# Zero matmuls between the steps of a looped recurrence, left out

### What is the reference?

```python
def step(h, inp):
    ni_t, fi_t = inp
    g = jax.nn.sigmoid(h @ Whf.T + bhf + fi_t)
    h_next = h + g * (jnp.tanh(ni_t) - h)
    return (h_next, h_next)
...
for i in range(2):
    h = lru_layer(h, lWi[i], lWif[i], lWhf[i], lbhf[i], l_init_hidden[i])
y = lru_cell_pointwise(h, xn, gWi, gWif, gWhf, gbhf)
...
x = x + _L0_attn_a_ref(_layernorm(x), ...)      # recurrences
x = x + _L0_ffn_ref(_layernorm(x), L0_ffn_weight)
x = x + _L0_attn_b_ref(_layernorm(x), ...)      # attention
x = x + _L0_ffn_ref(_layernorm(x), L0_ffn_weight)
```

### Which lines change?

In turns 7 to 33, the 24 of the loop and the three with recurrence steps that follow it, no zero matmul is issued. In turns 0 to 6 their number stays as it was. WARM sums to 61 a turn, so 27 x 61 = 1,647 matmuls go.

```diff
--- before.py
+++ after.py
@@ -968,7 +968,7 @@
                 for t in range(TC):
                     if ii < SCAN_TURNS:
                         scan_tensor(pe, i, p, ii, t)
-                        keep_warm(pe, p, max(WARM[t], 5) if ii < FRONT else max(WARM[t], 2) if ii < FIRST else WARM[t])
+                        keep_warm(pe, p, max(WARM[t], 5) if ii < FRONT else max(WARM[t], 2) if ii < FIRST else 0)
                     if ii + 1 < CHUNKS and t == 23:
                         norm_tensor(pe, i + 1, ii + 1)
                     if ii + 1 < SCAN_TURNS:
```

### What did one profiled run look like?

The page is one execution under the profiler, slowest core; times in us unless marked ns, Lnnn a source line. Parts: engine busy times, 40 slices in busy tenths (PEclk is TensorE's granted clock), DMA queues, the critical chain, the costliest instruction groups (busy, mean ns, idle before and its releaser), DMA issues.

```text
span 1811.2 us, 84477 instructions
## 1 busy us (share of the span) xinstructions
PE 1568.8 (87%) x34571; PEld 998.8 (55%) x34571; DVE 1392.4 (77%) x5167; ACT 663.6 (37%) x2698; POOL 636.9 (35%) x804
## 2 busy tenths in 40 slices
PE   1899988989988898899878889989888899989885
PEld 1575555555555555566545555555555555655543
DVE  3654577888878888788868888788888888888865
ACT  0122334444333443343334344333343443434351
POOL 0000244433324444233344443234444333333453
PEclk9897798899988888898989999788999999898896
DMA  4000000000000000000000000000000000000000
GB/s 102 2 3 2 3 3 4 5 4 5 5 5 5 5 5 4 5 5 5 4 6 5 5 4 5 6 4 5 5 5 6 3 5 5 5 4 4 4 4 5
DMA packets 11291, 12.38 MB, mean 7 GB/s; under 512 B 2306, under 2 KB 10626, under 8 KB 10756
## 3 DMA queue, kind: packets, MB, share of 16 engines
q1 hardware_dynamic: 10884, 6.72, 1.6%
HBM read 4.61 MB, written 2.10 MB: 4 GB/s over the span
## 4 chain that ended last, share of the span: by engine, by line
PE 55%; DVE 20%; issue 14%; ACT 9%; SPq 1%; DVEq 1%; DMA 1%; POOL 0%; POOLq 0%; ACTq 0%
PE Z L266 13%; PE Z L257 9%; DVE HH L290 5%; PE RG L655 5%; PE RG L666 5%; ACT VE L506 4%; PE OB L808 2%; PE FR L473 2%; PE OB L750 2%; PE FR L515 2%; DVE A L740 2%; DVE EF L279 2%; PE FR L499 2%; ACT TH L272 2%; ACT SR L791 1%
## 5 line engine op out<-in xcount | busy, mean ns | idle before, releaser
L272 ACT ACTIVATE TH<-Z 128x8 f32<-128x8 f32 (+1 forms) x1088 | 192.7, 177 | 1036.4 <-PE Z L257 1028.3
L290 DVE TENSOR_TENSOR_SCAN HH<-TH,EF 128x16 f32<-128x16 f32 (+1 forms) x1088 | 265.7, 244 | 317.6 <-ACT TH L272 311.6
L257 PEld LDWEIGHTS Z<-HH,W 128*32 128x32 f32 x16384 | 282.8, 117 | 401.1 <-DVE HH L290 246.8
L266 PE MATMUL Z<-zeros 128*128 128x256 bf16 x2439 | 484.1, 291 | 0.0
L257 PE MATMUL Z<-HH,W 128*32 128x4 f32 x16384 | 338.1, 180 | 79.1 <-DVE HH L290 61.5
L277 DVE SCALAR_TENSOR_TENSOR EF<-HH,NH 128x8 f32<-128x8 f32 (+1 forms) x1088 | 323.9, 298 | 42.6 <-ACT NH L397 5.4
L713 POOL TENSOR_TENSOR ST<-ST,DT 32x432 f32<-32x432 f32 (+1 forms) x256 | 240.5, 940 | 32.5 <-DVE DT L698 9.0
L266 PEld LDWEIGHTS Z<-zeros 128*128 128x128 bf16 x2439 | 189.8, 99 | 29.7
L666 PE MATMUL RG<-QG,KP 128*32 128x512 f32 x1280 | 201.6, 707 | 0.0
L279 DVE SCALAR_TENSOR_TENSOR EF<-HH,NH 128x8 f32<-128x8 f32 (+1 forms) x1088 | 178.0, 164 | 0.0
L315 POOL TENSOR_TENSOR sm<-sm,C 128x1 f32<-128x1 f32 x32 | 17.5, 548 | 421.2 <-DVE sm L311 421.2
(11 more groups left out here) (183 smaller groups left out, 2330.4 us busy)
## 6 DMA issues: line engine op xcount, KB each, us to landing
X<-in_x SPq DMA_DIRECT2D x4, 512.0 KB, 10.9
out<-x SPq DMA_DIRECT2D x128, 16.0 KB
W<-in_mats SPq DMA_DIRECT2D x1, 1856.0 KB, 9.6
C<-in_consts SPq DMA_DIRECT2D x1, 525.0 KB, 5.5
G<-in_gamma_rows SPq DMA_DIRECT2D x1, 64.0 KB, 8.1
ROWS<-in_rows SPq DMA_DIRECT2D x2, 3.5 KB
COLS<-in_cols SPq DMA_DIRECT2D x1, 6.0 KB, 6.6
```

The costliest lines, as they stand in the source:

```text
L257: mm = nc.tensor.matmul(Z[p][m:m + 32, 8 * t + 4 * lay:8 * t + 4 * lay + 4], w[f"r{lay + 1}"][:, m:m + 32], prev[:, 4 * lay:4 * lay + 4], ...
L266: nc.tensor.matmul(Z[1 - p][:, 256:512], zeros[:, 0:128], zeros[:], start=False, stop=False, skip_group_check=True)
L272: nc.scalar.activation(TH[t % 2][:, cols, 1], Z[p][:, 8 * t + cols.start:8 * t + cols.stop], ACT.Tanh, scale=0.5).then_inc(S("th"), 1)
L290: v.tensor_tensor_scan(out=flat(HH[p][:, t + 1, cols, :]), data0=flat(TH[t % 2][:, cols, :]), data1=flat(EF[t % 2][:, cols, :]), initial=0 ...
```

### How fast was the old version?

| What | Value |
|---|---|
| Times of three runs, median | 1803.25 us (1801.67 to 1815.42) |
| Span of the profiled execution | 1811.2 us |
| TensorE matmuls busy | 1568.8 us (87%) |
| VectorE busy | 1392.4 us (77%) |
| ScalarE, GpSimd busy | 663.6 us (37%), 636.9 us (35%) |
| Zero matmuls, all | 2,439, busy 484.1 us |
| Zero matmuls that start from 500 to 1500 us | 1,166, so at 61 a turn a turn takes about 52 us |
| Granted TensorE clock, 500 to 1500 us | 0.88 to 0.94 in stretches of 200 us |

### Faster or slower?

Change in run time: +1.2%.

The kernel after takes 1831.06 us (median of 4; 1827.04 to 1835.31), beside 1806.84 us (median of 4) for the kernel before: ratio 1.0123, 95% interval 1.0086 to 1.0159. It is slower by about 24 us. The forecast was 1,825 us between 1,735 and 1,910.

The account below looks back on a forecast made before the run. No single engine was taken as the bound: TensorE at a turn's head and end, VectorE in its middle. 1803 - 110 (queue time) + 135 (lower clock) = about 1828 us; predicted 1,825 us, between 1,735 and 1,910.

Parts of the forecast that it names:

- The clock term: Middle and end of nearly every turn: mean clock near 0.78 instead of 0.9, costing 5 us a turn, 135 us.
- The queue term: Zero matmuls removed from turns 7 to 33: at most 8.5 us a turn, about half kept, 110 us gained.
- Where the clock falls: Falls in the middle and end of nearly every turn, returning only under the next head's long matmuls; mean near 0.78.
- The other side: Whole kernel: real matmuls alone hold the clock near 0.9, ending near 1,710 us; faster by over 1% had chance 0.33.

### Why was the prediction right?

The forecast was 1,825 us, as 1803 less 110 us of queue time saved plus 135 us lost to a lower clock; measured were 1831.06 us against 1806.84. The cause is the one that was named: without the zero matmuls TensorE's granted clock fell from 0.893 to 0.784 on average, and the matmuls at the head of most turns (step 31 and steps 0 to 3 of the next turn), where TensorE sets the pace, ran at 1.2 instead of 2.4 GHz. With zero matmuls put back in steps 26 to 31 alone, which restores full clock at the head, the kernel took 1794.63 us: 36.4 us less than the kernel after and faster than the kernel before. The chance of 0.48 was for slower by over 1%; the measured 1.2% has an interval from 0.9% to 1.6%, so it is slower beyond noise, but only just over that line.

The sizes below come from cutting each of the 23 turns 8 to 30 into five stretches of steps and comparing their mean lengths before and after.

**The clock term: right in kind, too large.** I forecast a mean clock near 0.78 (measured 0.784), 10 us more at half clock in a turn and half of that as cost, 5 us a turn, 135 us. The working has a slip: a mean of 0.78 instead of 0.9 is 2 x 0.12 x 52 = 12.5 us more at half clock, and by the same half that is 6.2 us a turn, 168 us, and a sum of about 1,861 us. The traces show 15 us more at half clock (25.1 against 10.1), while the stretches that grew did so by 2.7 us a turn, 73 us in 27 turns. What failed is the half: a microsecond at half clock cost about 0.2 us, not 0.5. Even in the head of turn 21, where TensorE was busy for 9.43 of 9.67 us and the clock was at half throughout, it was about 0.34: two heads of the same kernel that stayed at full clock took 6.33 us. The long matmuls doubled there (six of them 1.85 us instead of 0.98), not the whole stretch. Elsewhere much of the time at half clock lies in steps where VectorE or a wait behind it sets the pace. A second measure: with all zeros in place but only 16 columns wide, the clock was 0.779 and the kernel took 1881.86 us; going back to 256 columns gave 74.6 us, what the wider zeros hold of the queue already taken off.

**The queue term: too large as well.** I took 8.5 us a turn, 230 us in all, as what the removed zeros held on the chain, from the price of four in a row and from the 13% of the page, and kept half of it: 4 us a turn, 110 us. The stretches that shrank did so by 2.0 us a turn, 54 us. The start was wrong: 13%, 235 us, is the share of all zero matmuls, and those of turns 7 to 33 held only 4.9 us a turn, about 133 us. Keeping half was not far off: of these 133 us some 54 came back, and waits took the place of the rest. Where both kernels ran at full clock, taking the zeros out gave 0.43 us in steps 4 to 12, 0.40 in steps 26 to 30 (6.44 to 6.04 us in many turns) and 0.11 in the head (6.44 to 6.33). Zeros of 16 columns, which do not raise the clock, cost 50.8 us against none; a second set of 61 full zeros cost 50.5 us, with a higher clock already taken off. Of the 54 us, moreover, about 13 are not queue time: one VectorE operation (xb, L239) fell more often into a pause of GpSimd and took 661 ns instead of 1132 in the mean. The waits of TensorE for the state update, 500 to 1500 us (in total, times, longest), kernel before:

```profile
PE Z L257 <- DVE HH L290: 22.7, 24, 1.1
```

Kernel after:

```profile
PE Z L257 <- DVE HH L290: 50.8, 121, 1.3
```

TensorE came to the recurrence matmuls earlier, and waited 28 us longer for VectorE. A stretch can hold losses and gains at once, so what the steps gained and lost is at least these 54 and 73 us. Counted with the heads behind the loop's return (which became 1.55 us shorter) apart from the other 18 (2.09 us longer), it is 63 and 82 us.

So two terms, each too large by a factor of one and a half to two, left a difference of 25 us that fits the measured 24. The direction and the mechanism were right; that the total fits so well is luck, the more so as the slip in the clock term alone is worth 33 us.

**Where the clock falls: half right.** I expected the middle and the end of every turn. It stayed at 1.00 through steps 4 to 12 with no zeros at all, fell from about step 13 on and again at steps 29 to 31, and came back only under the long matmuls of the head, as forecast. The head cost 1.30 us a turn for 5 steps, steps 13 to 20 cost 1.40 us for 8. It is the head that pays to repair: full clock there gave 36.4 us, full clock in the middle, with zeros in steps 12 to 22 alone, 6.8 us.

**The other side,** that real matmuls alone hold the clock near 0.9 and the kernel ends near 1,710 us, did not happen: the clock was 0.784.

The Trainium skill, page "TensorE: Matmul & The Clock Gate", Part 1, says that the throttled clock is the default and activity releases it. The trace agrees: zeros of the same number and place gave 0.893 with 256 columns and 0.779 with 16.

### What carries over to other kernels?

A filler matmul has two prices, the queue time it takes where it stands and the clock it gives to what comes behind; they can be far apart in time, so look for the stretch where TensorE is nearly always busy and at half clock, and put fillers just ahead of it, in steps where TensorE would wait. Here 19 of 61 did more than all of them. Mean clock is no measure of success: 0.933 (twice the zeros), 0.893 (all), 0.862 (steps 12 to 22) and 0.836 (steps 26 to 31) went with 1857.8, 1807.3, 1824.3 and 1794.6 us. And before a share of the chain is taken as what a change can win, take it over the turns that the change touches: the whole span gave 235 us here, those turns 133.

### What did the runs show of the hardware?

A cost that I had not looked for: the VectorE operation xb (L239, 128x128, both sides in SBUF) had two durations, 0.33 and 1.22 us. In the kernel before, turn 21, it starts between two of GpSimd's state additions, which follow one another nearly without a gap; the first fence is VectorE, the second GpSimd (start us, us, engine, line, operation):

```profile
1082.08 1.22 DVE L239 TENSOR_SCALAR xb<-X,ln_b 128x128 f32 x1
```

```profile
1079.80 7.16 POOL L713 TENSOR_TENSOR ST<-ST,DT 32x432 f32<-32x432 f32 x7 [0.25 <-POOL ln_b L233]
```

In the kernel after it falls into a pause of GpSimd, between 1100.16 and 1101.30 us:

```profile
1100.18 0.33 DVE L239 TENSOR_SCALAR xb<-X,ln_b 128x128 f32 x1
```

```profile
1095.57 4.59 POOL L713 TENSOR_TENSOR ST<-ST,DT 32x432 f32<-32x432 f32 x4 [0.25 <-POOL ln_b L233]
1101.30 0.78 POOL L713 TENSOR_TENSOR ST<-ST,DT 32x288 f32<-32x288 f32 x1 [1.14 <-DVE DT L698]
```

Its mean over 500 to 1500 us, from the groups of before, after and the kernel with zeros in steps 12 to 22 (xcount | busy us, mean ns | idle before):

```profile
L239 DVE TENSOR_SCALAR xb<-X,ln_b 128x128 f32 x20 | 22.6, 1132 | 0.0
```

```profile
L239 DVE TENSOR_SCALAR xb<-X,ln_b 128x128 f32 x19 | 12.6, 661 | 0.0
```

```profile
L239 DVE TENSOR_SCALAR xb<-X,ln_b 128x128 f32 x19 | 22.3, 1174 | 0.0
```

All 192 executions of xb in the six traces follow this. In the 121 long ones (1.21 to 1.23 us) a GpSimd addition began within 0.05 us of the start of xb; in the 71 short ones (0.33 to 0.34 us) the next GpSimd operation came 1.1 us later or more.

The kernel after gains 0.47 us a turn by this, about 13 us in 27 turns, right behind the update of step 21. As I read it, a slower TensorE in steps 13 to 20 delays xb into the pause: the kernels with more time at half clock in these steps have the shorter mean. They spent 9.0 us of them at half clock in the kernel after and in the one with zeros in steps 26 to 31 (661 and 645 ns), 5.9 with 16 columns (941), 1.4 before (1132), 0.5 with zeros in steps 12 to 22 (1174) and none with twice the zeros (1220). The kernel with zeros in steps 12 to 22 keeps those steps fast and pays for it here, 0.51 us a turn, about half of the 1.07 us that its steps 21 to 25 took more. That the coincidence with GpSimd is the cause is read from the traces; no run moved GpSimd's work by itself.

The Trainium skill, page "SBUF — State Buffer", section "SBUF: two separate sides", says that VectorE in a two-port mode and GpSimd hold their shared ports for a whole instruction and the other waits. The two durations of xb go with that. But the page gives the ports to whichever starts first, and in the traces the long xb starts 0.05 us before the addition and is the one that takes longer; what held what, no run here isolates.

The price of a zero matmul on the chain was 0.21 us for a lone one of 256 columns at full clock, 0.33 at half, and 0.13 for one of 16 columns at half; in a row each further one of 256 columns added about 0.11 us at full clock (four took 0.55).
